# Second half's projections moved ahead of the attention units, and more of the softmax on GpSimd

## What was changed

The second half's projections (keys, clusters, points, values, point norms, similarities) are issued in the prologue, and its values go to banks 4 and 5, as the first half's do, where they stood in banks 6 and 7. For n from 1 to 11 GpSimd scales unit n and then subtracts the maxima of unit n + 1, which VectorE did; before, GpSimd scaled units 4 to 11 and subtracted none. The orders of ScalarE, VectorE and GpSimd in the prologue follow. ScalarE normalises all 8 pooled images of the second half, where VectorE did 2 of them, and moves the values that VectorE moved.

```diff
-GPSIMD_SCALES = range(4, 12)
+GPSIMD_SCALES = range(1, 12)
-        values_in = [[bank[4], bank[5]], [left[1], right[1]]]
+        values_in = [[bank[4], bank[5]]] * 2
-        by_vector = [5, 2]
+        by_vector = 5
...
         # GpSimd
+            inverse_root(0, 1)
+            root_points(0)
+            root_norms(0)
...
             window_masks()
             inverse_root(1, 0)
+            root_points(1)
             inverse_root(1, 1)
-            root_points(1)
-            root_norms(1)
+            def subtract_maxima(n):
+                w = n % WINDOWS
+                pool.wait_ge(s_mx, n + 1)
+                g_.tensor_tensor(score[:, w, :, :], score[:, w, :, :], bc(smax[:, w, :].unsqueeze(2), [128, ROWS, WT]),
+                                 ALU.subtract).then_inc(s_sh, 1)
...
                 scale_probs(n)
+                subtract_maxima(n + 1)
+                if n == 3:
+                    root_norms(1)
...
         # ScalarE
-                 soft_exps, move_values, move_last_values, move_features, assign_exps), 0)
-            normalise_pooled(1, left_out=1)
+                 soft_exps, move_values, move_last_values), 0)
+            residual(2)
+            normalise_pooled(1)
+            move_features(0)
+            run((move_keys0, move_clusters), 1)
+            assign_exps(0)
+            run((move_values, move_keys1), 1)
             move_up(0)
-            normalise_pooled(1, done=PI - by_vector[1] - 1)
-            residual(2)
-            run((move_keys0, move_clusters), 1)
+            run((move_points, square_points), 1)
             residual(3)
+            move_last_values(1)
...
         # TensorE
+            project_keys0(1)
             keep_warm(3)
             spread_norms(0)
-            keep_warm(10)
+            run((project_clusters, project_values_left, project_keys1), 1)
             upsample(0)
-            keep_warm(2)
+            project_points(1)
             mix_features(0, (0, 1))
-            project_keys0(1)
-            keep_warm(2)
+            point_norms(1)
+            similarities(1)
             group_means(1, 0)
-            project_clusters(1)
+            keep_warm(2, bank[5])
             group_vars(1, 0)
             mix_features(0, (2, 3))
-            keep_warm(2, bank[4])
+            keep_warm(4, bank[5])
+            project_values_right(1)
             project_q((0, 0))
             project_k((0, 0), True)
             project_v((0, 0))
-            project_keys1(1)
...
             scores((0, 0))
-            project_points(1)
...
-            within = {0: (point_norms, project_values_left), 1: (hard_sums,), 2: (cluster_norms, point_products),
+            within = {1: (hard_sums,), 2: (cluster_norms, point_products), 3: (project_features, spread_norms),
...
-            late = {0: (project_values_right,), 1: (soft_sums,)}
+            late = {1: (soft_sums,)}
...
         # VectorE
+            add_bias(0)
+            maxima(0)
+            subtract(0)
+            center(1, 1)
             dve.wait_ge(s_masked, 8)
+            add_bias(1)
+            variance(1, 1)
+            inverse_sums(0)
+            scale(0)
+            shifts2(1)
+            maxima(1)
+            subtract(1)
...
+            run(second[0], 1)
+            for n in range(1, LEAD * WINDOWS):
                 if n in GPSIMD_SCALES:
-                    soften_with_gpsimd(n)
+                    inverse_sums(n)
+                    add_bias(n + 1)
+                    maxima(n + 1)
                 else:
-                    soften(n // WINDOWS, n % WINDOWS, True, True, (other_center,) if n == 0 else ())
-                run(second.get(n, ()), 1)
+                    soften(n // WINDOWS, n % WINDOWS, True, True)
+                run(second[n], 1)
```

More of the change, by code:

```diff
@@ L288, in build @@
         members = [[images(0), images(1)], [slice(0, 2), slice(2, PI), images(1)]]
-        means_in = [[bank[0], bank[6]], [bank[4], bank[4], bank[6]]]
-        vars_in = [[bank[1], bank[6]], [bank[5], bank[7][:, 256:], bank[7]]]
-        by_vector = [5, 2]
+        means_in = [[bank[0], bank[6]], [bank[7][:, 256:], bank[7][:, 320:], bank[6]]]
+        vars_in = [[bank[1], bank[6]], [bank[7][:, 256:], bank[7][:, 320:], bank[7]]]
+        by_vector = 5
         def size(norm, n):
@@ L485, in _ @@
             pool_clusters(1)
+            inverse_root(0, 1)
+            root_points(0)
+            root_norms(0)
+            pool.wait_ge(e_norms_root, 1)
             chain(g_.memset(wqkv_sb[C:128, :], 0.0))
@@ L567, in root_vars, with normalise_pooled @@
                 a.activation(table[:, 1:2], zeros[:, 0:1], ACT.Exp)
-            def normalise_pooled(g, left_out=0, done=0):
+            def normalise_pooled(g):
                 act.wait_ge(e_scale, g + 1)
                 act.wait_ge(e_pool, g + 2)
-                for b in range(PI * g + by_vector[g] + done, PI * (g + 1) - left_out):
+                for b in range(PI * g + (by_vector, 0)[g], PI * (g + 1)):
                     a.activation(xp[0:C, b, :], pool_sb[:, b, :], ACT.Identity, bias=shift[:, b:b + 1],
@@ L736, in _ @@
             normalise((0, 1))
[L738 to L747, removed]
+            move_q((0, 0))
+            move_k((0, 0))
+            move_v((0, 0))
+            normalise((0, 2))
+            normalise((0, 3))
+            move_q((0, 1))
+            move_k((0, 1))
+            exps((0, 0))
+            move_v((0, 1))
+            for move in (move_q, move_k, move_v):
+                move((0, 2))
             act.wait_ge(s_small, 48)
             exps((0, 1))
-            within = {1: (soft_exps, move_values), 4: (move_features,),
-                      5: (assign_exps,), 6: (move_up,)}
+            within = {1: (soft_exps,), 4: (move_features,), 5: (assign_exps,), 6: (move_up,)}
             late = {0: (other_pairs,)}
@@ L789, in group_means @@
                 pe.wait_ge(e_mv[norm], n + 1)
+                if (norm, n) == (1, 0):
+                    pe.wait_ge(e_k1_sb, PARTS)
                 mm(means_in[norm][n][0:C, 0:size(norm, n)], group_mean[:, :], mv[:, members[norm][n], 0], start=True,
@@ L1092, in _ @@
             keep_warm(11)
-            run((project_clusters, project_keys0, project_keys1, project_points, similarities, project_values_left,
-                 project_values_right, point_norms), 0)
+            run((project_clusters, project_keys0, project_keys1), 0)
+            group_means(0, 1)
+            run((project_points, similarities), 0)
+            group_vars(0, 1)
+            run((project_values_left, project_values_right, point_norms), 0)
+            keep_warm(2)
             run((hard_sums, soft_sums), 0)
-            group_means(0, 1)
-            keep_warm(4)
+            keep_warm(6)
             run((cluster_norms, point_products, project_features), 0)
-            group_vars(0, 1)
+            keep_warm(3)
+            project_keys0(1)
             keep_warm(3)
             spread_norms(0)
-            keep_warm(10)
+            run((project_clusters, project_values_left, project_keys1), 1)
             upsample(0)
-            keep_warm(2)
+            project_points(1)
             mix_features(0, (0, 1))
-            project_keys0(1)
-            keep_warm(2)
+            point_norms(1)
+            similarities(1)
             group_means(1, 0)
-            project_clusters(1)
+            keep_warm(2, bank[5])
             group_vars(1, 0)
             mix_features(0, (2, 3))
-            keep_warm(2, bank[4])
+            keep_warm(4, bank[5])
+            project_values_right(1)
             project_q((0, 0))
@@ L1115, in _ @@
             project_v((0, 0))
[L1116 removed]
             pe.wait_ge(e_x1, PP)
             scores((0, 0))
[L1120 removed]
             project_q((0, 1))
+            group_means(1, 1)
             project_k((0, 1), True)
@@ L1219, in pooled_scales, with normalise_clusters @@
                 shifts(0, g).then_inc(e_scale, 1)
-            def normalise_pooled(g):
+            def normalise_clusters(g):
                 b = images(g)
@@ L1229, in normalise_pooled @@
                 v.tensor_tensor(xc[0:C, b, :], xc[0:C, b, :], bc(shift[:, b].unsqueeze(2), few), ALU.add).then_inc(e_xc, 1)
-                for i in range(PI * g, PI * g + by_vector[g]):
+            def normalise_pooled(g):
+                for i in range(PI * g, PI * g + by_vector):
                     v.tensor_scalar(xp[0:C, i, :], pool_sb[:, i, :], scale4[:, i:i + 1], shift[:, i:i + 1], ALU.mult, ALU.add
                                     ).then_inc(e_xp, 1)
[L1234 to L1239, removed]
             shape = [C, PI, L0_HEADS, M_ALL]
@@ L1257, in cluster_keys, with square_keys @@
                 v.tensor_tensor(by_head(kc2, g), clusters(0, g), heads_of(mask32), ALU.mult).then_inc(e_kc2, 1)
+            def square_keys(g):
+                b = images(g)
                 dve.wait_ge(e_kc2, 2 * g + 1)
@@ L1450, in by_half, with add_bias, maxima, subtract @@
```

(93 more changed lines are left out.)

24 lines of the change are left out of this document (5 added, 19 removed).

## The program it belongs to

```python
x = x + L0_conv(_gn(x))      # block 0: clusters of pooled features
x = x + L1_conv(_gn(x))      # block 1: attention in shifted windows

# block 0, cut: y = W1 projection, split in streams p, k, v, k, v; 4 heads of 24
kc, vc = pool(k, 2, 2), pool(v, 2, 2)      # 4 clusters
ka, va = pool(k, 8, 8), pool(v, 8, 8)      # 64 points
w = one_hot(argmax(-d2(kc, ka)))           # second module: softmax(-d2)
agg = (vc + w @ va) / (1 + w.sum(-1))
assign = softmax(alpha * cosine(agg, pool(p, 8, 8)) + beta)
out = W2 @ resize(agg^T @ assign, 16, 16)

# block 1, cut: x rolled by (-4, -4), windows of 8 by 8, 12 heads of 32
q, k, v = to_windows(split(xs @ w_qkv))
dots = q @ k^T * 32**-0.5 + position bias + masks of the rolled windows
out = softmax(dots) @ v @ w_out + b_out    # rolled back by (4, 4)
```

## The kernel as it stood

| what | us |
|---|---|
| time, median of 3 runs (lowest to highest) | 227.01 (226.97 to 228.31) |
| time of the profiled execution | 228.33 |
| span of the profiled execution | 226.5 |
| TensorE matmuls busy | 214.1 (95%) |
| VectorE busy | 190.7 (84%) |
| ScalarE busy | 159.3 (70%) |
| GpSimd busy | 64.5 (28%) |

### Its profile

How to read it: one execution, slowest core, us unless ns; L and a number is a source line. 1 busy time by engine, 2 the same in 40 slices (tenths; PEclk the granted TensorE clock), 3 DMA queues, 4 the chain that set the end, 5 groups by cost and what they waited for, 6 DMA issues and landing times.

```text
span 226.5 us, 10273 instructions
## 1 busy us (share of the span) xinstructions
PE 214.1 (95%) x4334; PEld 184.4 (81%) x4334; DVE 190.7 (84%) x394; ACT 159.3 (70%) x341; POOL 64.5 (28%) x104
## 2 busy tenths in 40 slices
PE   7899999999999999999999899999999999999883
PEld 7759986678889887788878788888888888888673
DVE  6688558689899996899995999999999989999960
ACT  2853136765667777777868688888888888888662
POOL 7958424002005323622272040005003100500241
PEclk9999569999999999999999999999999999999999
DMA  5920000000000000100010001001000100000011
GB/s 159 256 37 4 1 3 0 1 3 3 4 3 3 3 3 3 38 3 1 6 38 4 0 6 38 4 0 35 0 0 0 35 0 0 18 17 0 3 38 38
DMA packets 5392, 4.57 MB, mean 20 GB/s; under 512 B 1969, under 2 KB 5266, under 8 KB 5362
## 3 DMA queue, kind: packets, MB, share of 16 engines
q1 hardware_dynamic: 5248, 4.13, 6.9%
q10 hardware_dynamic: 114, 0.00, 0.0%
HBM read 2.56 MB, written 1.57 MB: 18 GB/s over the span
## 4 chain that ended last, share of the span: by engine, by line
PE 51%; DVE 31%; POOL 6%; issue 6%; ACT 5%; DVEq 0%; POOLq 0%; ACTq 0%
PE banks L1028 8%; PE banks L1013 7%; PE banks L1039 6%; PE banks L1071 6%; PE banks L1056 6%; PE banks L994 5%; PE banks L1005 5%; DVE ssum L1487 3%; PE banks L781 3%; DVE smax L1496 3%; DVE score L1493 3%; DVE ssum L1466 2%; DVE score L1498 2%; PE banks L805 2%; DVE score L1480 2%
## 5 line engine op out<-in xcount | busy, mean ns | idle before, releaser
L510 POOL TENSOR_TENSOR fin_img<-fin,x 96x96 f32<-96x96 f32 (+2 forms) x28 | 20.4, 758 | 79.5 <-ACT fin L701 79.5
L678 ACT ACTIVATE score<-score 128x768 f32<-128x768 f32 x32 | 26.8, 838 | 11.8 <-DVE score L1498 6.1
L684 ACT ACTIVATE prob_t<-banks 128x768 f32<-128x768 f32 x32 | 25.9, 811 | 9.8 <-PE banks L1039 9.7
L1462 DVE TENSOR_TENSOR score<-banks,bias 128x768 f32<-128x768 f32 x24 | 23.0, 957 | 9.4 <-PE banks L1028 8.8
L1071 PEld LDWEIGHTS banks<-o_sb,wout_sb 128*96 128x96 f32 x192 | 24.0, 163 | 8.1 <-issue 4.3
L1028 PE MATMUL banks<-k_sb,q_sb 32*64 32x64 f32 x1536 | 29.7, 221 | 0.7 <-DVE score L1493 0.6
L1028 PEld LDWEIGHTS banks<-k_sb,q_sb 32*64 32x64 f32 x1536 | 25.9, 132 | 5.1 <-issue 2.4
L1013 PE MATMUL banks<-wqkv_sb,xn 128*128 128x384 f32 x64 | 29.2, 538 | 0.4 <-ACT q_sb L659 0.4
L994 PE MATMUL banks<-xn,wqkv_sb 128*128 128x128 f32 x192 | 27.1, 277 | 1.5 <-ACT v_sb L674 1.1
L1039 PE MATMUL banks<-ident,score 128*128 128x128 f32 x192 | 26.3, 273 | 1.7 <-DVE score L1480 1.7
L1005 PE MATMUL banks<-xn,wqkv_sb 128*128 128x128 f32 x192 | 26.7, 275 | 0.0
(11 more groups left out here) (163 smaller groups left out, 340.6 us busy)
## 6 DMA issues: line engine op xcount, KB each, us to landing
out<-fin_img SPq DMA_DIRECT2D x7, 192.0 KB, 2.1
x_sb<-in_x SPq DMA_DIRECT2D x4, 192.0 KB, 3.7
x_sb<-in_x SPq DMA_DIRECT2D x2, 384.0 KB, 6.5
wqkv_sb<-in_L_conv_w_qkv SPq DMA_DIRECT2D x1, 432.0 KB, 6.4
bias<-in_L_conv_pos_emb SPq DMA_DIRECT2D x16, 2.0 KB
w_sb<-in_L_conv_W SPq DMA_DIRECT2D x1, 180.0 KB
wout_sb<-in_L_conv_w_out SPq DMA_DIRECT2D x1, 144.0 KB, 7.0
interp_sb<-in_interp SPq DMA_DIRECT2D x1, 128.0 KB, 6.6
```

The lines of the kernel that those rows point to most:

```text
L678: a.activation(score[:, u[1], :, :], score[:, u[1], :, :], ACT.Exp).then_inc(s_ex, 1)
L684: a.activation(prob_t[:, u[1] % 2, :, :, :, :].rearrange("p h t b c -> p (h t b c)").rearrange("p (x c) -> p x c", x=2), home[:, :, 0:HALF ...
```

## Expected

Steps from 12 on were taken as TensorE-bound and untouched; before about 120 us the chain lay mostly on VectorE. Savings of 2 + 1 + 1.6 + 1.0 = 5.6 us gave 221.4 us, range 217.5 to 225.5 us.

## Timing with the edit

The kernel now needs 3.0% more time.

The changed kernel takes 232.64 us (232.54 to 235.83), the kernel before 227.66 us beside it: a ratio of 1.0299, with a 95% interval from 1.0241 to 1.0357. It is 3% slower. The times are medians of all executions and the ratios compare fast ones only, so a ratio need not be the quotient of two medians.

A forecast was written before the change was run, and what follows sets the result against it.

The forecast's parts named there:

- Two projections off the path save 2 us: Around the first scores: two second-half projections (0.86 and 1.04 us), issued earlier in place of matmuls of zeros, save about 2 us.
- 1 us saved between the first scores and unit 1's sums: Between the first scores and unit 1's sums: other second-half work moves forward too, an estimated 1 us saved.
- The loop of 5.55 us: Units' steps: sum to maxima 2.95 us, GpSimd's subtraction 1.47, exponential 0.85, plus three handovers, set a step near 5.55 us.
- forecast 2.6 us saved: Units 1 to 11: three steps save 0.55 us each (1.6 us) and seven save 0.15 us each (1.0 us).
- VectorE's second-half work fits into its wait: Units' steps: VectorE's work for block 0's second half fits into its wait within the loop of about 5.55 us.
- The way to the other side: GpSimd's longer subtraction and ScalarE's full queue stretch eleven steps to 6.3 us, near 230 us; slower by over 1%: chance 0.10.
- The fuller queue of ScalarE in the prologue: Prologue: ScalarE's fuller queue may hold up the assignment's exponential; the only term against the gain, given no size.

## Looking back

### Why the prediction was wrong

The forecast was 221.4 us, from a sum of 5.6 us saved; measured were about 5 us lost (232.64 against 227.66 us). The main cause is that the second half's projections, put into TensorE's queue ahead of the first attention unit, made that queue the path. From the upsampling of block 0's first half to the first bias the kernel took 15.65 us instead of 12.06, 3.6 of the 4.5 us by which the profiled spans differ, and 16.91 us in a second trace of the changed kernel. The granted clock was at its lower level there, which by my estimate is the larger part of the 3.6 us; about 1 us is left at full clock. With the prologue's part of the change alone the kernel took 232.22 us, slower than the kernel before by a ratio of 1.0184 (1.0102 to 1.0266); with GpSimd's subtraction alone on the kernel before it took 227.42 us, no measurable difference.

Point by point:

- **Two projections off the path save 2 us: wrong, and this is the step that failed most.** I took it that work issued "in place of matmuls of zeros" is free. But TensorE works in order. The points, point norms, similarities and last values (about 1.1, 1.0, 1.4 and 1.3 us) now stood between the upsampling and unit 0's query projection, where the kernel before had the keys and clusters (1.1 and 0.8 us). Before the change VectorE ended the last wait there (0.37 us); after it unit 0's window lay ready for 3.1 us before TensorE came to it. The fillers were not replaced there either: 8 stand ahead of the last values, 2.08 us. Without these 8 the first bias came 2.20 us sooner, and so did everything up to the sums of unit 11, which shows that this queue was the path.
- **The granted clock was not in my sum.** In the changed kernel it is at its lower level from 40 to 46 us, on the path. By like rows at both levels that costs 0.9 us for the second mixing (2.02 and 1.10 us), about 1 for the fillers (2.08 for 8; 1.06 for 8 at full clock near the end of the trace), 0.6 for the last values (1.49 and 0.92) and 0.3 for the query (1.24 and 0.94 us), near 2.8 of the 15.65 us. Traces with the same order and a low clock of about 3.5, 7 and 10 us in this stretch took 14.64, 15.65 and 16.9 us, which drawn out to no low clock is about 13.4 us; taking the rows' 2.8 us off leaves 12.8. So the order by itself costs some 0.8 to 1.4 us (12.06 before) and the low clock the rest. Both are estimates, as no trace had this order at full clock. In all nine traces with the changed prologue, whole or in part, the clock falls between 36 and 42 us. What makes it fall there is open; TensorE's rows show 5.35 of the 6 us before it busy. The Trainium skill ("TensorE: Matmul & The Clock Gate", Part 1, What's actually happening) has two levels of that clock, 1.2 and 2.4 GHz; the traces agree, with granted shares of 0.50 and 1.00 in all whole microseconds away from a transition.
- **Ahead of the upsampling the traces hide a loss.** This stretch was only 0.42 us longer (33.73 against 33.31 us), but the kernel before ran ten microseconds of it, 22 to 32 us, at the lower clock. One of its executions with a mean granted clock of 1.00 (224.56 us) had a span of 222.7 us. If the four later stretches kept their 193.2 us, its upsampling started at about 29.5 us (an estimate). The changed kernel's second trace had the full clock from 8 to 36 us and started the upsampling at 31.91 us, some 2.4 us later. This was not in my sum either, and which wait makes it is open.
- **1 us saved between the first scores and unit 1's sums: right**, 12.37 to 11.37 us. But that gain was paid for ahead of it: with three of the projections put behind unit 0's scores this stretch was 13.37 us, the one before it 3.3 us shorter, and the time only 0.5 us better (232.13 us).
- **The loop of 5.55 us: right as a loop, wrong as a forecast of the steps.** The bare step is 5.47 us, as the sum has it. But that gains nothing in the steps that were short already (units 4, 6 and 10: 5.47, 5.47 and 5.48 us instead of 5.09, 5.23 and 5.23). Of the forecast 2.6 us saved nothing came: the three steps from unit 1 lost 1.12 us (19.34 against 18.22) and the seven after them 0.35 (40.41 against 40.06). The sentence that failed is that VectorE's second-half work fits into its wait. Three of those works need ScalarE or GpSimd in their midst and stand there behind the loop's own subtraction and exponential, so they come after the wait and not in it: the assignment (7.11 us instead of 6.56), the soft weights of unit 1's step (7.02 instead of 6.71) and the square root of the norms on GpSimd (6.13 instead of 5.40). Where the block-0 work had no such link, the step did get shorter (units 7 to 9: 16.88 us instead of 17.95). With the subtraction back on VectorE the ten steps took 58.91 us instead of 59.75, the steps of the soft weights and the square root 6.47 and 5.72, but the assignment's still 7.01, so that the subtraction is not all that holds the last.
- **The way to the other side** named GpSimd's subtraction and a loop of 6.3 us, with 230 us. The direction came true, the mechanism only in part: the ten steps were 5.98 us each on average (5.83 before), and GpSimd's subtraction alone left the time as it was. The fuller queue of ScalarE in the prologue, the one term against the sum, did not hold up the assignment's exponential: in the second trace it started at 30.57 us, its input being ready at 30.54.
- **The centring, not seen at all.** VectorE's centring of the first half stands behind statistics of a later load and came 1.55 us later (10.29 against 8.74). With it put first the kernel took 231.66 us. In the kernel with the centring first and the other two costs undone the upsampling started at 31.59 us instead of 31.91, both at full clock, so the centring is only a small part of what is lost ahead of the upsampling.

What stays open: with the three costs undone together (the centring first, three projections behind unit 0's scores, the subtraction on VectorE) the kernel still took 230.43 us, 3.4 over the kernel before. Its trace is 0.7, 1.0 and 1.2 us longer in the three stretches after the upsampling. In the first of them the clock was low from 39 to 42.5 us and unit 0's query and key projections took 1.65 and 1.44 us instead of 0.94 and 0.83, which is more than the 0.7 us: the order is mended there, the clock is not. The three projections stood in one place behind unit 0, where the kernel before had spread the second half's projections over units 0 to 2; no run tried that spread with the rest of the change, and none moved the low clock away from this stretch.

### What to carry to other kernels

A filler in an in-order queue marks a gap of a certain length at a certain place; before real work is put there, measure the wait that the fillers fill, sum the work, and ask which engine ends the next wait. Work moved from a stretch that one engine limits (here VectorE, in the units) to a stretch that will be limited by the engine that does the work (TensorE, ahead of unit 0) is no gain, even if every piece is small. And when an operation of a loop goes to a slower engine, each side job that crosses the same engines inside the loop is delayed with it: check those steps one by one, not the bare loop. Last, before a difference between two traces is given to the change, see where each of them ran at the lower clock.

### What the runs showed of the hardware

A GpSimd operation held up operations of VectorE. During GpSimd's subtraction (77.03 to 78.50 us) a product of 128x128 elements, which takes 0.29 us in the kernel before, took 1.08 us in the changed kernel, to 78.65 us, just after GpSimd was done; first GpSimd, then VectorE:

```profile
77.03 1.47 POOL L518 TENSOR_TENSOR score<-score,smax 128x768 f32<-128x768 f32 x1 [0.33 <-DVE smax L1465]
```

```profile
77.30 0.23 DVE L1360 TENSOR_TENSOR cosine<-banks,alpha_row 128x128 f32<-128x128 f32 x1
77.57 1.08 DVE L1362 TENSOR_TENSOR cosine<-cosine,npt 128x128 f32<-128x128 f32 x1
```

The product ahead of it, with one input in PSUM, kept its 0.23 us. A like case took 1.47 us at 83.32 us. The Trainium skill ("SBUF — State Buffer", Who interferes with whom) states that a VectorE instruction with two SBUF inputs and a GpSimd instruction that reads SBUF exclude each other for their whole length, and that one with a single SBUF input is not affected; these rows agree. It cost little here, since VectorE would have waited for the exponential anyway.

Executions of one kernel differ with the granted clock: the kernel before took 224.5 to 224.6 us with a mean granted clock of 1.00, 226.7 to 227.1 us at 0.984 or 0.985, and 228.3 to 228.9 us at 0.977. Of the changed kernel's eight executions none had a mean above 0.978, and at 0.978 it took 232.2 to 233.3 us: at a like clock it is still some 4 us slower.
